# A block of windowed attention and a mixture of experts: the first round of tokens placed earlier, its rows carrying their own destination, large transfers set apart

**Profiler page.** One profiled execution on the slowest core, in us unless ns is written; L12 is line 12 of the kernel. 1 busy time (PEld: TensorE's weight loads), 2 busy tenths in 40 slices (PEclk: granted clock), 3 DMA queues, 4 the chain that ended last, 5 costly groups with the idle time before them and its releaser, 6 DMA issues.

```text
span 428.8 us, 12815 instructions
## 1 busy us (share of the span) xinstructions
PE 369.1 (86%) x5218; PEld 276.6 (65%) x5218; DVE 295.1 (69%) x595; ACT 157.6 (37%) x374; POOL 124.2 (29%) x140
## 2 busy tenths in 40 slices
PE   7866988989989999778797956799999999999972
PEld 4546777767868787767543445577777777764452
DVE  2756495957878798889847687466666666631566
ACT  1142243343634554221115100255555555521510
POOL 6300004012120413030367585034443444440000
PEclk9998898989999999896886979699999999999968
DMA  8766434646363635336022623233334332104823
GB/s 287 233 155 175 124 107 127 134 122 138 101 137 96 146 101 114 101 84 130 3 73 92 214 76 101 58 99 123 113 106 122 113 104 74 39 3 126 267 73 123
DMA packets 55046, 50.52 MB, mean 118 GB/s; under 512 B 22122, under 2 KB 50195, under 8 KB 54684
## 3 DMA queue, kind: packets, MB, share of 16 engines
q1 hardware_dynamic: 42704, 28.68, 25.6%
q10 hardware_dynamic: 8492, 12.62, 9.3%
q0 software_dynamic: 3792, 8.40, 5.4%
HBM read 28.75 MB, written 20.79 MB: 116 GB/s over the span
## 4 chain that ended last, share of the span: by engine, by line
PE 68%; DVE 16%; issue 8%; DMA 3%; POOL 2%; ACT 2%; ACTq 0%; SPq 0%; DVEq 0%; POOLq 0%
PE bank L1472 11%; PE bank L1487 10%; PE bank L1250 6%; PE bank L1315 6%; PE bank L1361 5%; PE bank L1269 4%; PE bank L1297 4%; PE bank L1424 4%; PE bank L1288 4%; PE bank L1330 3%; PE bank L1480 2%; PE bank L1455 2%; DMA first_region<-wmod 2%; PE bank L1308 2%; PE bank L1280 2%
## 5 line engine op out<-in xcount | busy, mean ns | idle before, releaser
L530 POOL DMA_INDIRECT yrows<-second_region,sloti x47 | 46.3, 985 | 78.2 <-ACT second_region L729 76.7
L1487 PE MATMUL bank<-w,second_region 88*128 x188 | 48.5, 380 | 0.6 <-DVE second_region L1118 0.6
L1472 PE MATMUL bank<-first_region,second_region 128*128 x141 | 43.7, 319 | 3.6 <-DVE second_region L1108 2.1
L1361 PE MATMUL bank<-xT_region,sw 128*128 128x512 f32 (+1 forms) x96 | 46.1, 636 | 0.0
L1472 PE MATMUL bank<-region,second_region 128*128 x141 | 43.5, 318 | 0.0
L477 POOL TENSOR_TENSOR rstd2s<-ve,cft 128x2 f32<-128x2 f32 x8 | 5.6, 705 | 130.7 <-DVE ve L881 130.7
L1315 PE MATMUL bank<-region 128*32 128x16 f32 x2048 | 34.9, 212 | 6.5 <-issue 6.5
L499 POOL DMA_INDIRECT hslots<-hx,posi x32 | 35.9, 1121 | 13.8 <-issue 9.0
L1315 PEld LDWEIGHTS bank<-region 128*32 128x32 f32 x2048 | 35.0, 159 | 6.7 <-issue 6.7
L1424 PE MATMUL bank<-sw,second_region 128*128 128x256 f32 (+1 forms) x96 | 26.7, 439 | 10.2 <-DVE second_region L1067 5.8
L1487 PEld LDWEIGHTS bank<-w,second_region 88*128 88x128 f32 x188 | 32.0, 190 | 4.0 <-issue 1.3
(11 more groups left out here) (173 smaller groups left out, 702.9 us busy)
## 6 DMA issues: line engine op xcount, KB each, us to landing
second_region<-hslots SPq DMA_DIRECT2D x47, 128.0 KB, 2.1
hslots<-zeros ACTq DMA_DIRECT2D x7, 768.0 KB
region<-vd SPq DMA_DIRECT2D x32, 128.0 KB, 4.4
region<-yrows SPq DMA_DIRECT2D x16, 256.0 KB, 5.8
modb<-moddram SPq DMA_DIRECT2D x8, 384.0 KB, 4.3
xs<-x SPq DMA_DIRECT2D x8, 256.0 KB, 4.0
vd<-second_region SPq DMA_DIRECT2D x8, 256.0 KB, 2.2
out<-xs SPq DMA_DIRECT2D x8, 256.0 KB, 2.1
```

The costliest lines, as they stand in the source:

```text
L530: gp.indirect_dma_start(yrows, bass.IndirectOffsetOnAxis(ap=sloti[:, s:s + 1], axis=0), yo[:, s % RING, :], None, bounds_check=TOPK * T - ...
L1361: last = pe.matmul(o[0:p], sw13[:, c, half * SI + f * P:half * SI + f * P + p], xT[:, c, g * GT * P:(g + 1) * GT * P], start=c == 0, stop= ...
L1472: last = pe.matmul(UP(s), parts[:, s % 2, m, c * P:(c + 1) * P], w13[c][:, bass.ds(experts[s], 1), :], start=m == c == 0, stop=m == EXACT ...
L1487: last = pe.matmul(YP(s), hT2[0:IH, s % 2, k, :], w2[:, k, bass.ds(experts[s], 1), :], start=k == 0, stop=k == 1)
```

**Starting point.**

| | us |
|---|---|
| median of 3 runs | 431.33 (429.45 to 431.46) |
| the profiled execution | 430.57 |
| its span, first to last instruction | 428.8 |
| attention iterations 0 to 4, turn to turn | 26.69, 24.10, 26.01, 23.61, 19.93 |
| TensorE busy | 369.1 (86%) |
| VectorE busy | 295.1 (69%) |
| first product of the expert stage | at 274.31 |

**Task.**

```python
mod = (silu(c) @ wmod).reshape(8, 6, 1, 256)         # sa, ca, ga, sb, cb, gb
h = layernorm(x) * (1 + ca) + sa
x = x + ga * attention(h)          # 32 heads of 8 channels, a window of 8 tokens either way
h = layernorm(x) * (1 + cb) + sb
x = x + gb * ffn(h)
# ffn: scores = sigmoid(h @ gate_w.T); the two best of 16 experts, weights normed to sum 1
#      y = shared_mlp(h) + sum over the two of weight * expert_mlp(h)   (silu(a) * b, then w2)
```

**Change tried.** Parts of one diff, cut to what matters:

- `placed(0)` and `new_tiles(0)` move ahead, to behind the first `less_maximum` of iteration 7; four of the first round's scatters now come ahead of `rstd2(6)`, five behind `modulated(6)`, eleven behind `rstd2(7)`.
- A row of `hslots` gets two more floats (1032 bytes in place of 1024): twice the token's number, and the mark of its first expert. `sloti` of a tile is then one small instruction on the fetched rows (`goes_to`); `lanes`, `lane_onehot`, `tile_onehot`, `sitters` and `who` go. Empty rows carry a number that the bounds check drops. Results lie in DRAM by token and choice.
- `owners` is one comparison, one sum and one matmul (`behinds`, `turn_owners`).
- `base` is split: `keep_shared` scales a shared tile out of its bank, and the addition to the tokens comes in the first expert tiles.
- Zeros come in 13 pieces, two per iteration; `load_second` in halves; `load_first` in four; `values_in` by halves with a semaphore each; `load_x` ahead of `values_out`; `modulation` waits for the next batch's scaled tokens; the second half of the first expert weights is issued by SP instead of ACT.
- `count(1)` comes one shared product earlier; `load_rows(0)` no longer waits for the shared products.

```diff
-ZEROED = B
+ZEROED = 2 * (B - 2) + 1
+FIRST_PARTS = 4
+RW = D + 2
+        hxw = sb("hxw", [P, TT, RW])
+        hx = hxw[:, :, 0:D]
-        hslots = nc.dram_tensor("hslots", [NS * P, D], F32, kind="Internal").ap()
+        hslots = nc.dram_tensor("hslots", [NS * P, RW], F32, kind="Internal").ap()
...
-            def values_in(b):
+            def values_in(b, u):
                 wait(sp, v_w, 16 * (b + 1))
-                wait(sp, z_p, U * b)
+                wait(sp, z_p, U * (b - 1) + u + 1)
...
             for b in range(B):
+                if b > 0:
+                    wait(sp, s_p, U * b + 2)
+                    values_in(b, 1)
                 if b + 1 < B:
                     spread_q(b + 1)
+                if b + 3 < B:
+                    wait(sp, k_s, b + 2)
+                    load_x(b + 3)
                 if b + 1 < B:
                     values_out(b + 1)
+                    values_in(b + 1, 0)
                     modulation(b + 1)
-                    values_in(b + 1)
...
+            sp.wait_ge(z_p, TT)
+            sp.dma_start(w13_late, w13T[:, STAGE:]).then_inc(ld_late, 16)
             def load_rows(s):
                 if s == 0:
                     sp.wait_ge(row_w, 16 * TOPK * TT)
-                if s == 0:
-                    sp.wait_ge(su_m, SK * AHEAD)
                 wait(sp, rT_p, s - RING + 1)
+                wait(sp, to_s, s - RING + 1)
...
             def main(it, first, after):                       # GpSimd
+                if after == 0:
+                    gp.wait_ge(row_z, 16 * ZEROED)
+                    for i in range(EARLY[0]):                 # EARLY = (4, 9)
+                        place_rows(0, i)
                 if not first:
                     rstd2(it - 1)
...
             def main(it, first, after):                       # VectorE
                 if after == 0:
                     ranked(0)
                 less_maximum(it, 0)
+                if after == 0:
+                    new_tiles(0)
+                    placed(0)
                 by_window(it, 1)
...
+            def keep_shared(t):
+                wait(dve, sy_p, t + 1)
+                dve.tensor_tensor(kept[:, t], YP(t), gbb[:, t // U, :], ALU.mult).then_inc(sya_s, 1)
             def base(t):
+                dve.wait_ge(sya_s, t + 1)
+                dve.tensor_tensor(xs[:, t, :], xs[:, t, :], kept[:, t], ALU.add).then_inc(sh_s, 1)
+            def goes_to(s):
+                wait(dve, fetch[s % RING], 16 * (s // RING + 1))
+                dve.scalar_tensor_tensor(sloti[:, s:s + 1], rows[:, s % RING, D + 1:D + 2], left_of[:, s:s + 1],
+                                         rows[:, s % RING, D:D + 1], ALU.is_equal, ALU.add).then_inc(to_s, 1)
...
                 if s + 4 < NS:                                # VectorE, expert tile s
                     less_high(s + 4)
+                    goes_to(s + 4)
+                if 1 < s < GT * AHEAD + 2:
+                    base(s - 2)
```

More of the change, by code:

```diff
@@ L64 @@
 NONE = 8192
+RW = D + 2
 FC = {}
 _w = 0
-for _n, _k in (("ident", P), ("window", QB), ("octets", KB), ("nhalf", 2), ("rev", E), ("lane", P), ("tile", NS),
-               ("turn", TOPK * TT), ("row1", 1), ("one", E)):
+for _n, _k in (("ident", P), ("window", QB), ("octets", KB), ("nhalf", 2), ("rev", E), ("row", 1), ("token", TT), ("one", E)):
     FC[_n] = (_w, _w + _k)
@@ L200, in build @@
         pos = sb("pos", [P, TOPK * TT])
-        posi = sb("posi", [P, 3, TOPK * TT], I32)
-        posf = sb("posf", [P, 2, TOPK * TT])
+        posi = sb("posi", [P, 1, TOPK * TT], I32)
         act_g = late.take("j t", (2, GT * P,))
         hid_g = late.take("j f t", (2, SK, GT * P,))
[L206 to L212, removed]
+        kept = region[:, TOPK * TT * D:TOPK * TT * D + GT * AHEAD * D].rearrange("p (t d) -> p t d", d=D)
+        owner = late.take("e", (ROUNDS * E,))
+        owners = late.take("j", (1,))
+        diagonal = late.take("s", (NS + NS % 2,), BF16)[:, 0:NS]
+        left_of = sb("left_of", [P, NS])
         sloti = sb("sloti", [P, NS], I32)
         expert = sb("expert", [P, NS + 2], I32)
-        rows = last.take("j d", (RING, D,))
+        at_rows = (TOPK * TT + GT * AHEAD) * D
+        rows = region[:, at_rows:at_rows + RING * RW].rearrange("p (j d) -> p j d", d=RW)
         parts = last.take("j m t", (2, EXACT, C * P,), BF16)
@@ L221, in build @@
         hT2 = last.take("j k t", (2, 2, P,))
+        last.at = late.at
         yo = last.take("j d", (RING, D,))
-        came = hx[:, U:].rearrange("p t d -> p (t d)").bitcast(BF16)
+        came = hxw[:, U:].rearrange("p t d -> p (t d)").bitcast(BF16)
         sw13_came = came[:, 0:C * 2 * SI].rearrange("p (c i) -> p c i", c=C)
@@ L237, in build @@
         nhalf = cft[:, FC["nhalf"][0]:FC["nhalf"][1]]
-        rev, lane, tileno, turn, row1, one = (cft[:, FC[n][0]:FC[n][1]] for n in (
-            "rev", "lane", "tile", "turn", "row1", "one"))
+        rev, rowno, token, one = (cft[:, FC[n][0]:FC[n][1]] for n in ("rev", "row", "token", "one"))
         identb = cbt[:, 0:P]
@@ L401, in _ @@
             sp.dma_start(moddram, modrow[:, :]).then_inc(mod_st, 16)
-            values_in(0)
+            for u in range(U):
+                values_in(0, u)
             load_x(2)
@@ L519, in _ @@
             rstd2(B - 1)
-            for i in range(FIRST, TOPK * ROUND[1]):
+            for i in range(EARLY[1], TOPK * ROUND[1]):
                 place_rows(0, i)
@@ L961, in main @@
                     chances(0)
-                elif after == 0:
-                    new_tiles(0)
                 over_sum(it, 0)
@@ L974, in main @@
                     chosen(0)
-                elif after == 0:
-                    placed(0)
                 over_sum(it, 1)
@@ L1128, in _ @@
             hidden(1)
+            for s in range(4):
+                goes_to(s)
             for s in range(NS):
@@ L1426, in down_shared, with turn_owners @@
                     last.then_inc(sy_p, 1)
[L1428 to L1434 removed]
+            def turn_owners():
+                pe.wait_ge(own_s, 1)
+                pe.matmul(owned_by, onesb, diagonal, start=True, stop=True).then_inc(own_p, 1)
             pe.wait_ge(ga_s, TT)
@@ L1448, in _ @@
                 down_shared(g)
-            sitters()
+                if g == 0:
+                    turn_owners()
             def turn_rows(s):
@@ L1546 @@
     cf[:, slice(*FC["rev"])] = E - np.arange(E)
-    cf[:, slice(*FC["lane"])] = row
-    cf[:, slice(*FC["tile"])] = np.arange(NS)
-    cf[:, slice(*FC["turn"])] = np.arange(TOPK * TT)
-    cf[:, slice(*FC["row1"])] = row[:, None] + 1
+    cf[:, slice(*FC["row"])] = row[:, None]
+    cf[:, slice(*FC["token"])] = TOPK * (row[:, None] + P * np.arange(TT))
     cf[:, slice(*FC["one"])] = 1.0
```

170 lines of the change are left out of this document (73 added, 97 removed).

**Estimate beforehand.** TensorE was taken to bound the kernel, with time lost in pauses behind large transfers and in routing bookkeeping. 430.57 minus 9.0 minus 7.3 plus 1.0 gave 415.3, median 416 us; forecast's own range 410 to 421, overall 408 to 426.

**After the run.** New time over old: 0.955, so faster.

The changed kernel takes **413.1 us** (median; 411.1 to 418.2) against 431.4, a ratio of 0.955 [0.948, 0.963]. Run again beside the last experiments (e9) it took 416.7 against 431.0, 0.967 [0.962, 0.972].

| kernel | up to the last batch's turn | from there to the first up product | to the last up product | to the end | span |
|---|---|---|---|---|---|
| before | 198.9 | 75.4 | 104.7 | 49.8 | 428.8 |
| transfers apart alone (e1) | 188.3 | 76.0 | 103.7 | 50.0 | 418.0 |
| changed, transfers joined (e2) | 197.9 | 67.3 | 108.6 | 48.8 | 422.5 |
| **changed** | **187.6** | **69.3** | **107.3** | **48.7** | **412.9** |
| zeros twice (e3) | 206.9 | 75.5 | 104.6 | 49.9 | 436.8 |

The account below looks back on a forecast made before the run.

Parts of the forecast that it names:

- Transfers apart: Attention: smaller transfers issued at different times shorten TensorE's pauses and keep its clock up; 9.0 us gained.
- The rival that pauses stay: Attention: instruction blocks wait whatever the size of the transfer pieces, giving 425 us; chance 0.20.
- by size leaves 0.9: 2.8 gained: Iteration 0's turn: the 3.66 us pause shrinks because 352 KB, not 704 and 768 KB, precedes the block.
- The clock: Attention iterations 0 to 2: shorter pauses keep the granted clock up, recovering half of 6.5 us busy time, 3.2.
- the two new pauses of 0.75: Attention: zeros twice per iteration and first expert weights in four parts add two pauses; 1.5 us lost.
- Routing: Between attention and experts: rows on the chip at 264.0 where TensorE came to them at 271.33; 7.3 us gained.
- so 3.1 us of cover remain: Routing: the shared expert's eight tiles end at 260.9, before the rows arrive at 264.0.
- the second rival: Routing: TensorE's shared products end last, their down products slowed by the lower clock; 418.5 us, chance 0.08.
- rival 4: Second round of routing: scatters not faster, 4.0 us more, 420 us; chance 0.06.
- rival 5: Routing: scatters of 1032-byte rows cost double, making the kernel slower than before, 434 us; chance 0.05.
- Experts: Expert tiles: one mark instruction per tile and additions in eight tiles on VectorE; 1.0 us lost, of 0 to 12.8.
- rival 3: Expert tiles: the mark's 0.2 us on VectorE delays every tile's down product, 9.4 us more, 425; chance 0.07.

Follow-up runs that it names:

- e9: The changed kernel unaltered, timed again as the yardstick beside the last experiments: 416.7 us, ratio 0.967.
- e1: The kernel before with the transfer edits only, except that the second half of the first expert weights stays on ACT: 418.0 us, ratio 0.967.
- e2: The changed kernel with its transfers put back together as before, everything else as changed: 429.1 us, ratio 0.997.
- e3: The kernel before with each piece of zeros followed by a second of the same size to memory nobody reads: 439.2 us, ratio 1.018.
- e4: The kernel before without the zeros of iterations 1 to 6, the experts' rows loaded from the input tokens instead: 421.8 us, ratio 0.977.
- e11: The kernel before with each piece of zeros cut into three back-to-back transfers at the same place: 425.2 us, ratio 0.988.
- e6: The changed kernel with four halves of PSUM banks instead of two for the first eight shared down products, and some waits moved: 414.2 us, ratio 0.963.
- e10: The kernel of e8, timed again in more rounds beside the changed kernel: 411.8 us, ratio 0.953.
- e8: The changed kernel with the edits of both e5 and e6: 411.0 us, ratio 0.954.
- e12: The changed kernel with one bf16-output and two fp32-output VectorE comparisons added beside the last scatters, results unused; profiled span 417.0 us.
- e5: The changed kernel with the first four marks moved on VectorE from behind hidden(1) to ahead of hidden(0): 413.7 us, ratio 0.958.

**Why the prediction was right, and where its steps were off.**

The 416 us were met within the range (413.1, and 416.7 when run again), and the mechanism of the largest term was the right one; single terms were off by up to 2.5 us, and that these cancelled was luck.

**Transfers apart: 9.0 forecast, 10.8 measured (e1).** The rival that pauses stay falls with e1, e4 and e11: without the zeros the 2.2 us pauses are not there. The rule of the Trainium skill ("Runtime: NRT & Kernel Launch", "Instruction fetch mechanics"), that crossing to the next block is mostly hidden, holds for most blocks and not behind a large transfer: between 28 and 200 us before, the instruction queue brings 30 blocks, and TensorE has seven pauses of over 0.7 us. Inside the term, iteration 0 was mis-sized: "by size leaves 0.9: 2.8 gained" became 2.89 left and 0.8 gained; the window gained 1.1. The working put only the weights ahead of that block. But SP now issues 256 KB of tokens at 31.73 and 384 KB of modulation rows at 32.23, right beside the weights, where before it did so at 28.16 and 28.70; in the 4 us ahead of the block's packet (32.70 to 36.65) SP's queue (q1) moves more than ACT's:
```profile
q1 hardware_dynamic: 500, 0.62, 55.5%
q10 hardware_dynamic: 99, 0.36, 34.2%
```
That these hold the block is read from the order of things, not tried. The pause also varies: it is 4.43, 5.11 and 5.35 in e2, e4 and e11, with the same bytes there as the 3.66. The clock gave more than the 3.2 taken, 4.0 of busy time in iterations 1 and 2 alone, but only 0.4 in iteration 0. Of the two new pauses of 0.75 one is seen, 0.95 in iteration 4, whose window is 1.0 longer. And size alone, with nothing set apart in time, is worth much of the term: e11 keeps 5.7.

**Routing: 7.3 forecast, 6.7 measured (e1 to the changed kernel), with another engine last.** The step that failed is "so 3.1 us of cover remain". It counted eight tiles at 1.38 with VectorE free to release a bank in 0.42; measured are 17.9 us from 236.57 to 254.49, with waits of 1.64 + 1.36 + 1.90 = 4.9 between the tiles and 5.84 for the last three, at a granted clock of 0.70 (248.65 to 254.33), where 4.1 were counted. TensorE came to the rows last: the second rival's place, by a round trip between two engines rather than by its clock. e6 and e10 show it: with four halves of banks the eight tiles take 11.3 and 10.7 us, where they take 16.0 to 18.7 in the profiles of the changed routing with two, and the load ends last. In e8, the same kernel as e10, they take 14.3, with a bank wait of 1.97, and end last once more: more banks lessen VectorE's late starts and don't remove them. The bookkeeping itself did better than said: from the last batch's turn to the second round's positions before 46.0 us (244.88 to the table's 198.9), now 43.0 (230.62), where the prediction kept them in place. That made up for the last landing, 3.5 us from the last scatter's end to the load where 1.45 were counted (e9, the same kernel, has 1.5).

**Scatters and wide rows.** Twelve scatters at 1.27 forecast, 1.27 measured: rival 4 falls, and e12 shows that such a comparison stretches a scatter again. The rule weighed there, that a two-input tensor operation leaves descriptor writing alone, is half of what the Trainium skill says ("SBUF — State Buffer", "Who interferes with whom"): by the other half an operation with two inputs in SBUF contends with a GpSimd instruction that reads SBUF. The traces agree with that half, by the 62 of 63 scatters, if a scatter counts as one because it takes its `posi` from there. Rows of 1032 bytes cost 0.96 like those of 1024: rival 5 falls.

**Experts: 1.0 lost forecast, 3.5 measured against e1 (2.2 by e9).** The mark and the additions fit into VectorE's gaps, as said. Of 50 us in steady tiles, e1 first, then the changed kernel (columns as above):
```profile
305.00:355.00 50.00, 49.09 (x307) 38.03 (x306) 34.28 (x89) 28.35 (x88) 21.66 (x23) 1.00 0.33 102
```
```profile
300.00:350.00 50.00, 49.28 (x310) 38.41 (x309) 37.02 (x111) 28.40 (x88) 21.67 (x23) 1.00 0.36 104
```
VectorE has 2.7 us more to do and TensorE's products come no slower: rival 3 falls. What the prediction didn't price is the one wait that the change adds to SP, for `to_s` ahead of each load: the fifth tile's load stood behind the first mark, and that mark behind `hidden(1)`. It cost 1.78 us of stall and, in the profiled execution, most of the rest at half clock (0.50 granted from 262.99 to 266.30). e5 takes the stall away, and not the whole loss: its experts still take 1.6 us longer than e1's.

**The end.** 1.1 to 1.3 us less behind the experts, forecast as nothing, aren't shown to be the change's: e8 and e12 have the changed routing and lack them (49.6 and 49.7), though e10 is the kernel of e8, and e4 has 0.8 of them with the routing of before. The cause wasn't tried.

**What to carry to other kernels.**

A pause of the busiest engine with nothing behind it, at the end of a large transfer, is worth a look at the instruction queue: cut the transfer into pieces of about 1 us, even without moving them, and look at the clock behind the pause, which it can cost as well. When a transfer is moved, look at what else is then ahead of the block. Where two engines hand two buffers to and fro, don't count the shorter leg as free; a second pair of buffers tests whether they end the stage. And each wait that a change adds to a queue of loads is a term of its own: ask what stands ahead of the instruction that releases it.

**What the runs showed of the hardware.**

A block of instructions came after the transfer that was ahead of it in the engines, 3.1 us into a burst of two transfers, and not after the burst (e3); three transfers of 256 KB back to back left pauses of 0.39 and 1.19 us where one of 768 KB left 2.21 and 2.02 (e11). TensorE went on 1.3 to 1.7 us after its block's packet had ended (seven pauses before). A GpSimd scatter that began while VectorE ran an operation of two inputs in SBUF ended 0.83 to 0.84 us after that operation (62 of 63 over all traces, up to 2.81 us long in e12), with fp32 output as with bf16. In the changed kernel VectorE started on the second to fourth shared tile 2.5 to 4.3 us after the recorded end of its products, and in e6 it waited up to 3.78 us with the products through; recorded ends are modelled, and which of the two is late stays open.
